# A grouped mixture of experts: the hidden bias folded into the matrices, one packed owner load per four tiles, and bn_stats for the inner layer norm

**Profile.** The page is one execution under the profiler, slowest core; times in us unless marked ns, Lnnn a source line. Parts: engine busy times, 40 slices in busy tenths (PEclk is TensorE's granted clock), DMA queues, the critical chain, the costliest instruction groups (busy, mean ns, idle before and its releaser), DMA issues. The chain is left out here.

```text
span 1965.9 us, 31203 instructions
## 1 busy us (share of the span) xinstructions
PE 1691.6 (86%) x10277; PEld 1121.0 (57%) x10277; DVE 1166.7 (59%) x3013; ACT 821.1 (42%) x2113; POOL 739.2 (38%) x964
## 2 busy tenths in 40 slices
PE   6745686655999999999999997969999899999999
PEld 5534464443566555765567655445765565655656
DVE  6846454544775756757567575466757655554655
ACT  2310254642554555635556354315645522222222
POOL 3424314144664744647446474004647400000000
PEclk8865788978999999999999998989999999999999
DMA  8020111111000000000000000000000273734452
GB/s 290 1 69 22 52 32 51 33 35 35 3 1 1 1 2 1 1 1 2 2 1 2 1 1 2 0 1 1 1 2 1 75 211 115 210 117 123 134 163 86
DMA packets 63838, 92.51 MB, mean 47 GB/s; under 512 B 11072, under 2 KB 29120, under 8 KB 62912
## 3 DMA queue, kind: packets, MB, share of 16 engines
q1 hardware_dynamic: 61632, 86.32, 14.3%
q0 software_dynamic: 2048, 4.20, 0.7%
HBM read 80.53 MB, written 9.96 MB: 46 GB/s over the span
## 5 line engine op out<-in xcount | busy, mean ns | idle before, releaser
L1563 POOL TENSOR_TENSOR rows<-rows,rinv 128x512 f32<-128x512 f32 x192 | 198.2, 1060 | 144.5 <-DVE rinv L1799 144.5
L2470 ACT ACTIVATE region_b<-psum 128x512 f32<-128x512 f32 x132 | 78.8, 597 | 258.0 <-PE psum L2432 257.9
L1725 ACT ACTIVATE rows<-psum,nmax 128x512 f32<-128x512 f32 x192 | 130.1, 684 | 124.8 <-DVE nmax L1792 124.7
L2508 DVE TENSOR_TENSOR region_b<-region_b,psum 128x512 f32<-128x512 f32 x128 | 87.9, 686 | 128.4 <-ACT region_b L2470 126.0
L2444 PEld LDWEIGHTS psum<-region_c,region_b 128*128 128x128 f32 x1024 | 132.1, 192 | 56.1 <-issue 43.7
L1791 DVE TENSOR_REDUCE lg<-psum 128x2 f32<-128x1024 f32 x128 | 155.7, 1216 | 5.7 <-PE psum L1609 2.3
L1908 POOL TENSOR_TENSOR rows<-rows,rinv 128x128 f32<-128x128 f32 (+2 forms) x192 | 127.1, 684 | 75.5 <-DVE rinv L2077 75.5
L1803 DVE COPY turned<-psum 128x512 f32<-128x512 f32 x128 | 88.4, 690 | 92.3 <-PE psum L1621 91.9
L2072 DVE TENSOR_REDUCE nmax<-psum 128x1 f32<-128x128 f32 (+3 forms) x256 | 113.7, 486 | 40.8 <-PE psum L1954 39.8
L1609 PE MATMUL psum<-region_a,region_b 64*128 64x256 f32 x1024 | 132.2, 397 | 2.9 <-ACT rows L1725 2.9
L2444 PE MATMUL psum<-region_c,region_b 128*128 128x128 f32 x1024 | 133.4, 275 | 1.5 <-DVE region_b L2516 1.5
(11 more groups left out here) (740 smaller groups left out, 3632.1 us busy)
## 6 DMA issues: line engine op xcount, KB each, us to landing
pt<-gates SPq DMA_DIRECT2D x128, 128.0 KB, 3.1
ysb<-gates SPq DMA_DIRECT2D x128, 128.0 KB, 3.6
region_a<-in_eg SPq DMA_DIRECT2D x32, 256.0 KB, 3.4
region_a<-in_eu SPq DMA_DIRECT2D x32, 256.0 KB, 3.5
region_c<-in_weights SPq DMA_DIRECT2D x32, 256.0 KB, 4.7
sorted<-kctx SPq DMA_DIRECT2D x2, 1536.0 KB, 14.2
turned<-sorted SPq DMA_DIRECT2D x12, 256.0 KB, 3.1
made<-rows SPq DMA_DIRECT2D x12, 256.0 KB, 3.4
```

The costliest lines, as they stand in the source:

```text
L1563: nc.gpsimd.tensor_tensor(row(u, j), row(u, j), rinv[:, 2 * u + j:2 * u + j + 1].broadcast_to([P, S]), ALU.mult).then_inc(s.pn, 1)
L1725: nc.scalar.activation(row(u, j), s_bank(u, j), ACT.Exp, bias=nmax[:, 2 * u + j:2 * u + j + 1], accum_out=sum_column(u // T, u % T, j)).th ...
```

**Starting point.**

- median of 3 runs: 1967.96 us (1967.61 to 1969.69)
- profiled execution, its own time: 1967.84 us
- span of its trace: 1965.9 us
- busy: TensorE matmul, VectorE, ScalarE, GpSimd: 86%, 59%, 42%, 38%
- mean granted clock of TensorE: 0.933 of full speed
- TensorE busy, 195 to 245 us and 295 to 345 us: 32.85 and 31.71 of 50 us
- first and last bias of the page loop (L1332): 245.6 and 450.7 us

**Task.**

```python
x = x + jnp.tanh(g_ffn[1]) * _L1_ffn_ref(_layernorm(x, axis=-1), ...)

def _L1_ffn_ref(x, Wr, br, W1, b1, g1, be1, W2, b2, g2, be2):   # E, K, D, F = 8, 2, 128, 512
    xt = x.reshape(-1, D)
    logits = xt @ Wr + br
    p = jax.nn.softmax(logits, axis=-1)
    probs, idx = jax.lax.top_k(p, K)
    probs = probs / probs.sum(axis=-1, keepdims=True)
    h = jnp.einsum('td,edf->etf', xt, W1) + b1[:, None, :]
    h = _layernorm(jax.nn.relu(h), g1, be1)
    y = jnp.einsum('etf,efd->etd', h, W2) + b2[:, None, :]
    y = _layernorm(jax.nn.relu(y), g2, be2)
    gate = (jax.nn.one_hot(idx, E, dtype=x.dtype) * probs[..., None]).sum(axis=1)
    out = jnp.einsum('te,etd->td', gate, y)
```

**Change tried.** The bias b1 goes into the first matrix once, in the second block: W1 becomes (I - 1/D) W1 + b1/D, and each normalised, transposed row gets 1 added, so that one product gives the biased hidden row (a normalised row has a mean of 0). ScalarE takes ReLU straight from PSUM into a ring of three buffers; VectorE takes mean and variance from there with bn_stats and bn_aggr; the ReLU of the outer rows goes to GpSimd. VectorE reads one packed word for each quad and takes the four experts out of it by register arithmetic, at each use. The inputs of the second block are loaded ahead of the clearing of semaphores, and the first three quads at its end. The page rows have three buffers instead of two, in and out; batch 1 is gathered into a buffer of its own; the gathers of batches 2 and 3 are put between the first eight steps of the attention.

```diff
-        b1_rows = part(region_b, 0, [P, E8, F1])
+        page_rows = part(region_b, F1, [P, 3, 4, D])
+        page_t = part(region_b, 4 * F1, [P, 2, 4 * P])
+        page_y = [part(rows2, F1 * n, [P, 4, D]) for n in range(3)]
...
+        hid = part(turned, 0, [P, 3, F1])
+        found_b = [part(rows2, 2048, [P, K1, T, D]), part(turned, 5 * F1, [P, K1, T, D]), part(bias2, 0, [P, K1, T, D]),
                    part(weights, g2_at, [P, K1, T, D])]
...
+        def load_pages(sp, s, q):
+            lo = 4 * P * (q % QUADS)
+            sp.dma_start(page_rows[:, q % 3, :, :],
+                         sorted_1[q // QUADS][lo:lo + 4 * P, :].rearrange("(j p) d -> p j d", p=P)).then_inc((s.in_0, s.in_1, s.in_2)[q % 3], 16)
...
+                    if 3 <= q < n_quads:
+                        if q == QUADS:
+                            group_ready(sp, "scattered")
+                        sp.wait_ge(s.xt, q - 2)
+                        load_pages(sp, s, q)
                     if q >= 5:
-                        store(q - 5)
+                        n = q - 5
+                        sp.wait_ge(s.yo, 4 * (n + 1))
+                        lo = 4 * P * (n % QUADS)
+                        sp.dma_start(made_1[n // QUADS][lo:lo + 4 * P, :].rearrange("(j p) d -> p j d", p=P),
+                                     page_y[n % 3]).then_inc(out_sem(n), 16)
...
+                    of_expert[k] = nc.tensor.value_load(owner_pe[0:1, k // PAGES, k % PAGES:k % PAGES + 1], min_val=0,
+                                                        max_val=(E8 - 1) * EXPERT_1)
                     if j == 0:
                         pe.wait_ge(s.xtc, q + 1)
                     if k >= 2:
-                        pe.wait_ge(s.hb, k - 1)
-                    of_expert[k] = owner(nc.tensor, owner_pe, k, EXPERT_1)
+                        pe.wait_ge(s.relu, k - 1)
                     nc.tensor.matmul(up_bank(k), page_t[:, q % 2, P * j:P * (j + 1)], region_a[:, bass.ds(of_expert[k], F1)],
                                      start=True, stop=True).then_inc(s.up, 1)
...
-                    nc.scalar.activation(page_t[:, q % 2, :], bank(0), ACT.Copy).then_inc(s.xtc, 1)
+                    nc.scalar.activation(page_t[:, q % 2, :], bank(0), ACT.Identity, bias=one_col[:, 0:1]).then_inc(s.xtc, 1)
...
-                def relu_and_square(k):
-                    q, j = k // 4, k % 4
-                    act.wait_ge(s.hb, k + 1)
-                    if j == 0 and q >= 2:
-                        act.wait_ge(s.hv, q - 1)
-                    nc.scalar.activation(hid[:, k % 2, :], hid[:, k % 2, :], ACT.Relu,
-                                         accum_out=hsum[:, q % 2, j:j + 1]).then_inc(s.relu, 1)
-                    act.wait_ge(s.relu, k + 1)
-                    nc.scalar.activation(squared[:, k % 2, :], hid[:, k % 2, :], ACT.Square,
-                                         accum_out=hsq[:, q % 2, j:j + 1]).then_inc(s.sq, 1)
-
-                def relu_rows(q):
-                    act.wait_ge(s.yb, 4 * (q + 1))
-                    nc.scalar.activation(page_y[:, q % 2, :, :], page_y[:, q % 2, :, :], ACT.Relu).then_inc(s.yrelu, 1)
+                def relu(k):
+                    act.wait_ge(s.up, k + 1)
+                    if k >= 3:
+                        act.wait_ge(s.th, k - 2)
+                        act.wait_ge(s.hst, k - 2)
+                    nc.scalar.activation(hid[:, k % 3, :], up_bank(k), ACT.Relu).then_inc(s.relu, 1)
 
                 for k in range(n_pages + 9):
                     if k == 0:
                         copy_rows(0)
+                    if k < n_pages:
+                        relu(k)
                     if 1 <= k <= n_pages:
                         copy_hidden(k - 1)
-                    if k < n_pages:
-                        relu_and_square(k)
                     if k % 4 == 1 and k // 4 + 1 < n_quads:
                         copy_rows(k // 4 + 1)
-                    if k >= 7 and k % 4 == 3 and k // 4 - 1 < n_quads:
-                        relu_rows(k // 4 - 1)
...
-                def add_bias(k):
-                    if k == PAGES:
-                        group_ready(dve, "owner")
-                    dve.wait_ge(s.up, k + 1)
+                def at_row(q, j):
+                    return bass.ds((of_quad[q] // 8 ** j) % 8 * D, D)
+
+                def hidden_stats(k):
+                    dve.wait_ge(s.relu, k + 1)
                     if k >= 2:
-                        dve.wait_ge(s.th, k - 1)
-                        dve.wait_ge(s.sq, k - 1)
-                    at_row = owner(nc.vector, owner_512, k, F1)
-                    nc.vector.tensor_tensor(hid[:, k % 2, :], up_bank(k), region_b[:, bass.ds(at_row, F1)],
-                                            ALU.add).then_inc(s.hb, 1)
-
-                def hidden_var(q):
-                    dve.wait_ge(s.sq, 4 * (q + 1))
-                    link(nc.vector.tensor_tensor(hvar[:, 0, :], hsum[:, q % 2, :], hsum[:, q % 2, :], ALU.mult))
-                    nc.vector.scalar_tensor_tensor(out=hvar[:, 1, :], in0=hvar[:, 0, :], scalar=-1.0 / F1, in1=hsq[:, q % 2, :],
-                                                   op0=ALU.mult, op1=ALU.add).then_inc(s.hv, 1)
+                        dve.wait_ge(s.hmv, k - 1)
+                    nc.vector.bn_stats(hstats[:, k % 2, :], hid[:, k % 3, :]).then_inc(s.hst, 1)
+
+                def hidden_var(k):
+                    q, j = k // 4, k % 4
+                    dve.wait_ge(s.hst, k + 1)
+                    if j == 0 and q >= 2:
+                        dve.wait_ge(s.hrstd, q - 1)
+                    nc.vector.bn_aggr(hmean[:, q % 2, j, :], hstats[:, k % 2, :]).then_inc(s.hmv, 1)
 
                 def rows_bias(q):
                     dve.wait_ge(s.dn, 4 * (q + 1))
                     dve.wait_ge(s.hrstd, q + 1)
-                    if q >= 2:
-                        wait_stored(dve, q - 2)
-                    of_quad[q] = [owner(nc.vector, owner_128, 4 * q + j, D) for j in range(4)]
+                    if q >= 3:
+                        wait_stored(dve, q - 3)
                     for j in range(4):
-                        nc.vector.scalar_tensor_tensor(out=page_y[:, q % 2, j, :], in0=y_rows(4 * q + j), scalar=hrs[:, j:j + 1],
-                                                       in1=bias2[:, bass.ds(of_quad[q][j], D)],
-                                                       op0=ALU.mult, op1=ALU.add).then_inc(s.yb, 1)
+                        nc.vector.scalar_tensor_tensor(out=page_y[q % 3][:, j, :], in0=y_rows(4 * q + j), scalar=hrs[:, j:j + 1],
+                                                       in1=bias2[:, at_row(q, j)], op0=ALU.mult, op1=ALU.add).then_inc(s.yb, 1)
...
-                for k in range(n_pages + 9):
-                    if k < n_pages:
-                        add_bias(k)
+                for k in range(n_pages + 8):
                     q = k // 4 - 1
-                    if 0 <= q < n_quads:
-                        if k % 4 == 1:
-                            hidden_var(q)
-                        if k % 4 == 2:
-                            rows_bias(q)
-                        if k % 4 == 3:
-                            rows_stats(q)
-                    if 0 <= q - 1 < n_quads and k % 4 == 0:
+                    if 2 <= k <= n_pages + 1:
+                        hidden_var(k - 2)
+                    if 1 <= k <= n_pages:
+                        hidden_stats(k - 1)
+                    if k % 4 == 0 and 0 <= q - 1 < n_quads:
+                        rows_stats(q - 1)
+                    if k % 4 == 1 and 0 <= q < n_quads:
+                        if q == QUADS:
+                            group_ready(dve, "owner")
+                        of_quad[q] = nc.vector.value_load(owner_quad[0:1, q // QUADS, q % QUADS:q % QUADS + 1])
+                    if k % 4 == 2 and 0 <= q < n_quads:
+                        rows_bias(q)
+                    if k % 4 == 3 and 0 <= q - 1 < n_quads:
                         rows_centre(q - 1)
                         rows_add(q - 1)
...
+                    if k % 4 == 1 and 0 <= q < n_quads:
+                        pool.wait_ge(s.hmv, 4 * (q + 1))
+                        if q >= 1:
+                            pool.wait_ge(s.yb, 4 * q)
+                        link(nc.gpsimd.tensor_scalar(rtmp[:, :], hmean[:, q % 2, :, 1], LN_EPS, float(F1), ALU.add, ALU.mult))
+                        nc.gpsimd.tensor_tensor(hrs[:, :], rtmp[:, :], neg_half[:, :], ALU.pow).then_inc(s.hrstd, 1)
+                    if k % 4 == 3 and 0 <= q < n_quads:
+                        pool.wait_ge(s.yb, 4 * (q + 1))
+                        nc.gpsimd.tensor_scalar(page_y[q % 3], page_y[q % 3], 0.0, None, ALU.max).then_inc(s.yrelu, 1)
...
+            def gather(pool, lo=0, count=K1 * T):
+                if lo == 0:
+                    wait_stored(pool)
+                for n, t in ((m // T, m % T) for m in range(lo, lo + count)):
```

(120 more changed lines are left out.)

56 lines of the change are left out of this document (15 added, 41 removed).

**Predicted.** The prediction took TensorE to bound the page loop at about 11.8 us a quad. Savings of 24 + 6 + 6 + 5 + 2 = 43 us gave 1925 us, range 1905 to 1944, with 0.92 for faster by over 0.2%.

**After the run.** The kernel now needs 3.1% less time.

The changed kernel takes 1908.64 us (1905.7 to 1909.34, 4 runs) against 1967.98 us beside it: ratio 0.9694, 95% interval 0.9677 to 0.9711, so 59 us less. The profiled execution took 1909.09 us.

The account below looks back on a forecast made before the run.

Parts of the forecast that it names:

- the sum of 43 us: Whole kernel: savings of 24 + 6 + 6 + 5 + 2 us, giving 1925 us.
- A quad of about 11.8 us, bounded by TensorE; 24 us saved.: Page loop: with bias pass and loads off TensorE's path, a quad falls from 13.8 to about 11.8 us, 12 x 2.0.
- Most of the other 40 us, routing and gathers, stays; 6 us off.: Page loop beyond undisturbed quads: most of 40 us stays; batch 1's own buffer and shorter lists save 6 us.
- The early load of the first quads takes about 6 of 7.7 us.: Start of the page loop: loading the first quads early removes about 6 of TensorE's 7.7 us wait.
- The early inputs take about 5 us off the second block, and the fold fills part of the wait.: Start of the second block: early inputs save about 5 of 14.4 us; the fold's products fill part of the wait.
- The last quad loses its register loads on the way to the store, 2 us.: End of the page loop: the last quad has no register loads before the store, saving 2 us.
- Spreading the late gathers is worth nothing or a little loss.: Late gathers: spreading them was forecast to bring nothing or a little loss, with no term in the sum.
- The way to the other side, register arithmetic at 0.5 us for each of twelve instructions.: Page loop: register arithmetic costs 6 us a quad, VectorE bounds it at about 15.5 us a quad; time 1976 us.

**Why the prediction was right in the whole and wrong in its parts.**

The forecast was 1925 us, from 1905 to 1944, faster; 1908.64 us was measured. The side and the range held. Of the sum of 43 us hardly a term did: the page loop won 70 us where 30 were forecast, and the rest of the program lost 12 where 13 were to be won. That these errors of opposite sign partly cancelled is luck.

**The main cause.** In the old page loop VectorE added the bias between the first product and the ReLU, so TensorE waited for VectorE's in-order list. In an undisturbed quad, four pages that no routing or gather interrupts, of 13.8 us that list had 7.3 us of work and stood still for 6.5: 2.1 us for the row ReLU on ScalarE, 2.0 for four register loads, 1.9 for the Square that freed a hidden buffer, 0.6 for TensorE. The change took the pass off TensorE's way and emptied the list of these waits; the quad then takes 9.2 us, in which TensorE is busy without a gap. Shown by putting things back into the changed kernel: with all of the old list's work and waits in their old places a quad takes 13.9 us again and the kernel 1973.0 us against 1908.6. None of the pieces that were put back singly does it: with the VectorE pass alone a quad takes 10.0 us (1923.3 us), with the four register loads alone 9.2 (1912.5), with ScalarE's sums alone 9.2 (1905.3). With pass and loads it takes 11.0 (1928.9), with pass, loads and the row ReLU 11.4 (1932.7). How the last 2.5 us share out over two hidden buffers, the Square, ScalarE's old order, the per-page load and the loads' place behind the waits was not separated.

- **"A quad of about 11.8 us, bounded by TensorE; 24 us saved."** The mechanism held, the size failed. The step that failed was adding up listed lengths, 1.02 + 0.66 + 1.06 = 2.74 us a page. A page's products start 2.19 us apart in the changed kernel, because each group begins before the listed end of the last, and a quad takes 9.2 us. At that pace 47 pages save 54 us (47/4 x 4.6). The Trainium skill says the same in TensorE: Matmul & The Clock Gate, under Step-by-step, on what each phase is for: the drain of one matmul overlaps the fill of the next, so that back-to-back matmuls cost less than their latency. The trace agrees, with 2.19 against 2.68 us. The kernel before showed it already: its first product started 0.89 us ahead of the transposes and these 0.49 ahead of the second product (380.80, 381.69, 382.18), and some of its pages stood 2.3 us apart, below the bound I had put.
- **"Most of the other 40 us, routing and gathers, stays; 6 us off."** Partly wrong. What the loop took beyond the undisturbed pace went from 43 us (205.1 - 47/4 x 13.8) to 29 (137.2 - 47/4 x 9.2), 14 us less. With the old list put back it was 36 us (199.4 - 47/4 x 13.9), so about half of the 14 went with that list; the cause of the other half stays open.
- **"The early load of the first quads takes about 6 of 7.7 us."** Right: the way from the second block's end to the first product went from 9.3 to 1.8 us, 7.5 less.
- **"The early inputs take about 5 us off the second block, and the fold fills part of the wait."** Right for the inputs, wrong for the fold. VectorE waited 8.1 us for the inputs where it had waited 13.2, and with the fold left out the block is 7.0 us shorter than before. With the fold it became 3.1 us longer. The fold does not only fill a wait: its 16 products run among the fronts, in the same list, from 111 to 149 us at a granted clock of 0.50. With the fold left out the kernel took 1895.9 us, 12.8 less, and 10.1 of this lie in the second block.
- **"The last quad loses its register loads on the way to the store, 2 us."** Wrong: from the last product to the attention's block it took 15.9 us instead of 14.8. By the timelines the last outer bias follows the last product by 6.7 us instead of 7.2, and its norm's last pass follows the bias by 6.3 instead of 4.6: the row ReLU on GpSimd takes 1.5 us where ScalarE took 0.61, and the outer norm now stands one step later. No run tests this.
- **"Spreading the late gathers is worth nothing or a little loss."** Wrong in size. The attention's first batch became 11.9 us longer; with the gathers back at the block's start the kernel took 1891.4 us, 17 less. The step that failed was to put this term at nothing without a reason: each pair of gathers holds GpSimd for 2.26 us ahead of a shift that ScalarE's exponential waits for, and with the gathers at the start ScalarE's waits for that shift fell from 9.7 to 0.6 us. The Trainium skill's GPSIMD Engine Reference, When to use GPSIMD, says that GpSimd's own cores generate the descriptors of a DMA issued through it; the trace agrees, with 0.94 to 0.99 us of GpSimd for most of the gathers.
- **The way to the other side, register arithmetic at 0.5 us for each of twelve instructions.** It did not happen: these instructions follow each other with no more than one gap of 0.2 us in the whole loop, even where VectorE's list all but fills the quad.

**What to carry to other kernels.**

Before an engine's work is called a bound, read the distances between starts in the trace, not the sum of lengths; and read an in-order list as work plus the waits that stand in it, because an engine that is busy for half of a loop can bound all of it. Removing one such wait pays little while the others stay, so judge them together and by what bounds the loop next. A side job is free only if the list that it is put into has nothing urgent behind it: here a fold and some gathers, both meant to fill gaps, cost 13 and 17 us of the kernel's time (10 and 15 in the stretches that they stand in).

**What the runs showed of the hardware that was not expected.**

- From 111 to 149 us TensorE was busy for 37.67 of 38 us with the fold's products and the first fronts, and its granted clock stayed at 0.50 (the 1.2 GHz level); the two instructions of a 128 x 512 product of the fold took 2.08 us from start to end. In an undisturbed quad of the page loop the same engine, busy for all of 9.2 us, was granted 1.00, and the first product, of the same size, took 1.02 us. What tells the two apart no run here shows.
- Four register loads in a row leave VectorE idle for 2.0 us where they stand behind its waits, in the kernel before and with its list put back, and for 1.8 us with the loads alone put back, where the quad did not become longer for it; taking the four values out of one packed register showed no cost.
- A ReLU of 128 x 512 in SBUF took 1.5 us on GpSimd and 0.61 on ScalarE.
